# Four float32 products a trip turned into three rounded products each, with a rest part made on VectorE

**Profiler page.** One profiled execution on the slowest core, in us unless ns is written; L12 is line 12 of the kernel. 1 busy time (PEld: TensorE's weight loads), 2 busy tenths in 40 slices (PEclk: granted clock), 3 DMA queues, 4 the chain that ended last, 5 costly groups with the idle time before them and its releaser, 6 DMA issues.

```text
span 4300.2 us, 84942 instructions
## 1 busy us (share of the span) xinstructions
PE 4039.5 (94%) x29620; PEld 3727.0 (87%) x29620; DVE 3842.1 (89%) x7400; ACT 3530.7 (82%) x5191; POOL 3240.4 (75%) x3713
## 2 busy tenths in 40 slices
PE   1999979999999999999999999999999998888888
PEld 0666759999999999999999999999999998888888
DVE  5788749999999999999999999999999999888888
ACT  5333249999998999999899999989999999888887
POOL 3677778888888888888888888888888884444444
PEclk8999979999999999999999999999999999999999
DMA  8455432222223222222322222232222222000000
GB/s 293 127 162 154 115 117 82 80 76 79 81 74 103 80 79 76 80 81 74 103 79 80 75 81 80 75 101 80 80 75 80 80 75 66 1 1 1 1 1 25
DMA packets 219556, 349.45 MB, mean 81 GB/s; under 512 B 77837, under 2 KB 155558, under 8 KB 219142
## 3 DMA queue, kind: packets, MB, share of 16 engines
q0 software_dynamic: 82496, 224.47, 18.0%
q1 hardware_dynamic: 125983, 92.31, 7.9%
q10 hardware_dynamic: 10663, 27.24, 1.8%
HBM read 304.96 MB, written 38.91 MB: 80 GB/s over the span
## 4 chain that ended last, share of the span: by engine, by line
PE 74%; DVE 17%; ACT 4%; POOL 2%; DMA 2%; issue 1%; ACTq 0%; DVEq 0%; SPq 0%; POOLq 0%
PE MM L1364 38%; PE AGG L1272 12%; PE TR L1356 12%; DVE st L1098 5%; DVE T L1121 4%; DVE v_low L1134 4%; PE XB L1284 4%; PE MM L1314 3%; ACT T L710 3%; PE TR L1272 1%; POOL gat_even L515 1%; PE MM L1321 1%; PE XB L1278 1%; DVE ve L1103 1%; DMA gat_odd<-xn_d,src_cur 1%
## 5 line engine op out<-in xcount | busy, mean ns | idle before, releaser
L515 POOL DMA_INDIRECT gat_even<-xn_d,src_cur x1513 | 1520.6, 1005 | 408.2 <-issue 349.4
L1364 PE MATMUL MM<-w_high,v_high 128*125 128x256 f32 x6000 | 1745.9, 291 | 0.0
L1364 PE MATMUL MM<-w_high,v_low 128*125 128x256 f32 x6000 | 1683.8, 281 | 0.0
L1364 PE MATMUL MM<-w_low,v_high 128*125 128x256 f32 x6000 | 1679.7, 280 | 0.0
L725 ACT ACTIVATE T<-T,sh,rs 125x256 f32<-125x256 f32 x2102 | 1111.8, 595 | 22.1 <-DVE sh L1108 21.6
L1364 PEld LDWEIGHTS MM<-w_high,v_high 128*125 128x125 f32 x6000 | 1115.7, 186 | 0.0
L1364 PEld LDWEIGHTS MM<-w_low,v_high 128*125 128x125 f32 x6000 | 1115.5, 186 | 0.0
L1364 PEld LDWEIGHTS MM<-w_high,v_low 128*125 128x125 f32 x6000 | 1112.3, 185 | 0.0
L1121 DVE SCALAR_TENSOR_TENSOR T<-T,MM 125x1024 f32<-125x1024 f32 x725 | 884.3, 1220 | 222.2 <-ACT T L710 219.3
L1098 DVE BATCH_NORM_STATS2 st<-T 125x6 f32<-125x512 f32 x1500 | 992.8, 705 | 0.2 <-ACT T L720 0.2
L498 POOL TENSOR_TENSOR rs<-ve,minus_half 125x4 f32<-125x4 f32 x755 | 789.2, 1045 | 150.2 <-DVE ve L1103 142.9
(11 more groups left out here) (181 smaller groups left out, 2593.5 us busy)
## 6 DMA issues: line engine op xcount, KB each, us to landing
gat_even<-xn_d,src_cur POOLq DMA_INDIRECT x1513, 2.8
g_u<-gen_d SPq DMA_DIRECT2D x100, 125.0 KB
g_x<-in_x SPq DMA_DIRECT2D x100, 125.0 KB
a_x<-in_x SPq DMA_DIRECT2D x24, 512.0 KB, 6.5
xn_d<-a_x ACTq DMA_DIRECT2D x24, 512.0 KB, 5.8
x_cur<-x_d SPq DMA_DIRECT2D x25, 448.0 KB
out_rows<-x_cur SPq DMA_DIRECT2D x25, 448.0 KB
a_x<-xn_d ACTq DMA_DIRECT2D x20, 512.0 KB, 4.1
```

The source lines that it names most:

```text
L515: pool.indirect_dma_start(gat[gathered_in(j)][c][:], None, xn_d, bass.IndirectOffsetOnAxis(ap=src_cur[j % 2][:, c:c + 1], axis=0)).then_in ...
L1364: last = mm(MM[b][0:R, t // 2, t % 2 * D:(t % 2 + 1) * D], rows_, w, start=k == 0, stop=k == len(products) - 1)
```

**Starting point.**

- median of 3 runs: 4299.61 us (4299.41 to 4301.06)
- profiled execution, its own time: 4302.26 us
- span of the profile: 4300.2 us
- busy over the span: PE 94%, PEld 87%, DVE 89%, ACT 82%, POOL 75%
- 1400 to 2400 us, busy: PE 993.13 us, DVE 946.56 us, ACT 912.34 us, POOL 847.17 us
- granted clock in that stretch: 1.00
- the product lines (L1284): 224 records of 378 ns for w_agg, 224 for w_mix from 1400 to 3500 us

**Computes.**

```python
xn = _layernorm(x, axis=-1)
# gnn: support = xn @ W_gnn; msgs = support[src] * edge_weight[:, None]
#      relu(segment_sum(msgs, dst))
# mix: linear attention with 4 heads over all nodes, out @ wo.T + bo
x = x + gnn(xn) + mix(xn)
h = _layernorm(x, axis=-1)
for _ in range(30):                       # ffn
    h = h + 0.01 * jnp.tanh(h)
    h = h * jax.nn.sigmoid(h)
    h = _layernorm(h, ln_w, ln_b)
    h = h @ W.T + b                       # 256 x 256
x = x + h
```

**Change tried.** Each of the four products of a trip reads its transposed tile as two fp32r tiles: xb_high, which ScalarE writes where it wrote xb_t, and xb_low, which VectorE makes from XB and xb_high. The weights w_agg and w_mix are split once, ahead of the trips. The product is then six fp32r matmuls in place of two float32 ones. The products outside the trips stay as they were.

```diff
--- before.py
+++ after.py
@@ -189,6 +189,10 @@
         w_plus = sb("w_plus", [128, 2, D])
         w_high = sb("w_high", [128, 2, D], F32R)
         w_low = sb("w_low", [128, 2, D], F32R)
+        agg_high = sb("agg_high", [128, 2, D], F32R)
+        agg_low = sb("agg_low", [128, 2, D], F32R)
+        mix_high = sb("mix_high", [128, 2, D], F32R)
+        mix_low = sb("mix_low", [128, 2, D], F32R)
         lnw_c = sb("lnw_c", [128, 2])
         lnb_c = sb("lnb_c", [128, 2])
         lnb_b = sb("lnb_b", [128, 2, 128])
@@ -250,6 +254,8 @@
         x_r = sb("x_r", [128, D])
         g_out = [sb(f"g_out{e}", [128, D]) for e in range(2)]
         xb_t = sb("xb_t", [128, 2, R])
+        xb_high = sb("xb_high", [128, 2, R], F32R)
+        xb_low = sb("xb_low", [128, 2, R], F32R)
         x_n = sb("x_n", [128, D])
         x_1 = sb("x_1", [128, D])
         x_st = sb("x_st", [128, 6])
@@ -671,10 +677,10 @@
             with act.Fori(0, n_zero) as i:
                 act.dma_start(rows(gen_d, i * 2, 2), zeros[0:R]).then_inc(S("zeroed"), 16)
 
-            def xb_copy(v, raised):
+            def xb_copy(v, raised, to):
 
                 act.wait_ge(S("xb_transposed"), v + 1)
-                nc.scalar.activation(xb_t[:].rearrange("p b r -> p (b r)"), XB[:, 0:2 * R], ACT.Copy, bias=1.0 if raised else 0.0).then_inc(S("xb_copied"), 1)
+                nc.scalar.activation(to[:].rearrange("p b r -> p (b r)"), XB[:, 0:2 * R], ACT.Copy, bias=1.0 if raised else 0.0).then_inc(S("xb_copied"), 1)
 
             def x_copy(i, use):
                 act.wait_ge(S("x_summed"), i)
@@ -775,7 +781,7 @@
                 if s + 2 < K_TILES:
                     k_square(s + 2)
                 for j in tiles_at(s, TRANSPOSE_LAG):
-                    xb_copy(j, False)
+                    xb_copy(j, False, xb_t)
                 for q in range(QUADS):
                     if s == QUAD_STEP[q] - 1:
                         early_copy(q)
@@ -815,13 +821,13 @@
                     if not (last and s + 2 >= SLOTS):
                         norm(n + 2, (s + 2) % QUADS, BY_ACT[xx])
                     if xx and s == X_AT[0]:
-                        xb_copy(xb_use(t, 0), True)
+                        xb_copy(xb_use(t, 0), True, xb_high)
                     if xx and s == B_TAIL + 1:
-                        xb_copy(xb_use(t, 1), False)
+                        xb_copy(xb_use(t, 1), False, xb_high)
                     if xx and s == X_AT[1]:
-                        xb_copy(xb_use(t, 2), True)
+                        xb_copy(xb_use(t, 2), True, xb_high)
                     if g and s == A_TAIL + 1:
-                        xb_copy(xb_use(t, 3), False)
+                        xb_copy(xb_use(t, 3), False, xb_high)
                     if end and s + QUADS >= SLOTS:
                         if not last:
                             q = s % QUADS
@@ -922,6 +928,8 @@
                     link(v.scalar_tensor_tensor(out=w_plus[:, b, :], in0=c_row[:], scalar=1.0 / D, in1=w_ffn[:, b, :], op0=ALU.mult, op1=ALU.add))
                 link(v.tensor_copy(w_high[:], w_plus[:]))
                 link(v.tensor_tensor(w_low[:], w_plus[:], w_high[:], ALU.subtract))
+                link(v.tensor_copy(agg_high[:], w_agg[:]))
+                link(v.tensor_tensor(agg_low[:], w_agg[:], agg_high[:], ALU.subtract))
                 v.memset(p_t[:, 21:22], 0.0).then_inc(S("w_ffn_ready"), 1)
             def a_bn(g):
 
@@ -1074,6 +1082,9 @@
                 link(v.tensor_tensor(bo_row[:], K_MM[0][:, 0:D], bo_row[:], ALU.subtract))
                 for b in range(2):
                     v.scalar_tensor_tensor(out=w_mix[:, b, :], in0=bo_row[:], scalar=-1.0 / D, in1=w_mix[:, b, :], op0=ALU.mult, op1=ALU.add).then_inc(S("mix_ready"), 1)
+                dve.wait_ge(S("mix_ready"), 2)
+                link(v.tensor_copy(mix_high[:], w_mix[:]))
+                v.tensor_tensor(mix_low[:], w_mix[:], mix_high[:], ALU.subtract).then_inc(S("mix_ready"), 1)
 
             def x_stats(i):
                 dve.wait_ge(S("x_summed"), i + 1)
@@ -1132,6 +1143,12 @@
 
                 dve.wait_ge(S("transposed_copied"), n + 1)
                 v.scalar_tensor_tensor(out=v_low[b][:], in0=TR[:, :, 0:4 * R], scalar=1.0, in1=v_high[b][:], op0=ALU.add, op1=ALU.subtract).then_inc(S("low_ready"), 1)
+
+            def xb_rest(use, raised):
+
+                dve.wait_ge(S("xb_copied"), use + 1)
+                v.scalar_tensor_tensor(out=xb_low[:].rearrange("p b r -> p (b r)"), in0=XB[:, 0:2 * R], scalar=1.0 if raised else 0.0,
+                                       in1=xb_high[:].rearrange("p b r -> p (b r)"), op0=ALU.add, op1=ALU.subtract).then_inc(S("xb_low_ready"), 1)
 
             def f_end(n, q, b, r):
 
@@ -1199,6 +1216,14 @@
                         f_stats(n + 3, (s + 3) % QUADS)
                     if not (last and s + 1 >= SLOTS):
                         f_low(n + 1, 1 - b)
+                    if xx and s == X_AT[0] + 1:
+                        xb_rest(xb_use(t, 0), True)
+                    if xx and s == B_TAIL + 2:
+                        xb_rest(xb_use(t, 1), False)
+                    if xx and s == X_AT[1] + 1:
+                        xb_rest(xb_use(t, 2), True)
+                    if g and s == A_TAIL + 2:
+                        xb_rest(xb_use(t, 3), False)
                     if xx:
                         for c in chunks_at(s + SLOTS, HOT_LAG)[1]:
                             g_hot(t * 2 + (EARLY_G - 1), c)
@@ -1282,6 +1307,15 @@
                 pe.wait_ge(S("xb_copied"), use + 1)
                 for b in range(2):
                     last = mm(XB[0:R, 0:D], xb_t[:, b, :], w[:, b, :], start=b == 0, stop=b == 1)
+                last.then_inc(S("xb_multiplied"), 1)
+
+            def xb_multiply_split(high, low, use):
+                pe.wait_ge(S("mix_ready"), 3)
+                pe.wait_ge(S("xb_copied"), use + 1)
+                pe.wait_ge(S("xb_low_ready"), use - (EARLY_G - 2))
+                products = [(part[:, b, :], w[:, b, :]) for b in range(2) for part, w in ((xb_high, high), (xb_high, low), (xb_low, high))]
+                for k, (part, w) in enumerate(products):
+                    last = mm(XB[0:R, 0:D], part, w, start=k == 0, stop=k == len(products) - 1)
                 last.then_inc(S("xb_multiplied"), 1)
 
             def g_transpose(j, read, value):
@@ -1444,11 +1478,11 @@
                     f_multiply(n, b, r * QUADS + (s - 2) - (SLOTS - QUADS) + 1 if last and s - 2 >= SLOTS - QUADS else None)
                     if xx:
                         if s == X_AT[0] + 1:
-                            xb_multiply(w_mix, xb_use(t, 0))
+                            xb_multiply_split(mix_high, mix_low, xb_use(t, 0))
                         if s == B_TAIL + 2:
-                            xb_multiply(w_agg, xb_use(t, 1))
+                            xb_multiply_split(agg_high, agg_low, xb_use(t, 1))
                         if s == X_AT[1] + 1:
-                            xb_multiply(w_mix, xb_use(t, 2))
+                            xb_multiply_split(mix_high, mix_low, xb_use(t, 2))
                         if s == X_AT[0]:
                             x_transpose(t * 2, "g_done", t * 2 + (EARLY_G - 1))
                         if s == B_TAIL + 1:
@@ -1459,7 +1493,7 @@
                             g_chunk(t * 2 + (EARLY_G - 1), c)
                     if g:
                         if s == A_TAIL + 2:
-                            xb_multiply(w_agg, xb_use(t, 3))
+                            xb_multiply_split(agg_high, agg_low, xb_use(t, 3))
                         if s == A_TAIL + 1:
                             g_transpose(t * 2 + EARLY_G, "attention_copied", t * 2 + 2)
                         first_tile, second_tile = chunks_at(s, MUL_LAG)
```

**Forecast.** It took TensorE, almost never idle in the trips, as the bound: 0.94 us lag less 0.15 us saved, times 159, adds 125 us, less about 10 us returned, giving 4414 us, 8 times in 10 between 4365 and 4445.

**Effect.** New time over old: 1.0331, so slower.

The changed kernel takes 4442.97 us (median of 8 runs, 4438.79 to 4446.26) against 4299.51 us for the kernel before in the same session (8 runs, 4298.56 to 4303.45). The ratio is 1.0331, with a 95% interval of 1.032 to 1.0342: slower by 143.5 us. The prediction was 4414 us, with a range of 4365 to 4445 us. The time lies in the range, 2 us from its upper end.

The account below looks back on a forecast made before the run.

Parts of the forecast that it names:

- The product gets shorter by 0.15 us: TensorE's products on XB: six rounded matmuls take about 0.71 us instead of 0.86 us, 0.15 us less per product.
- the 24 us of the sum: TensorE's products on XB: 0.15 us saved in each of 159, 24 us less if nothing else moves.
- VectorE ends v_low after TensorE's 24 matmuls, each time: VectorE's queue: v_low ends after TensorE could start the product; with the rest part the lag averages 0.94 us and returns.
- The rest part adds 0.35 us behind v_low: VectorE, behind v_low: one added operation of 250 columns per product, estimated at 0.4 us, 0.35 us past v_low's end.
- 0.79 us per product: TensorE, at each product on XB: 0.94 us lag less 0.15 us saved; 125 us over 159 products.
- the 10 us, a guess: TensorE's existing waits for v_low: about 10 us of the loss should come back there.
- Splitting the two weights: Done once: costs a few us at most, mostly beside other work.
- The strongest way to the other side: VectorE gains on TensorE after the first stall, waits vanish, giving 4276 us; chance of faster by over 0.2% 0.06.

**Why the prediction held, and by what it was short.**

**The main cause** is TensorE standing still in front of each of the four small products of a trip. VectorE makes the rest part (xb_low) behind v_low, the low part of the next quad, in its queue, and v_low itself ends 0.5 to 0.6 us after TensorE is through the 24 matmuls of the slot. The product, which before the change started at once and took 0.86 us, now starts 1.00 us late and takes 0.80 us. That is 0.94 us for each of 159 products, 149 us by this account, against 143.5 us measured (4299.5 to 4443.0 us). With the same operations, but the rest part made ahead of the statistics, TensorE doesn't wait and the kernel takes 4294.9 us.

**The product gets shorter by 0.15 us.** Right. With the six rounded matmuls and no wait for a rest part the product took 0.71 us against 0.86 us. Two float32 matmuls take 0.43 us each, a rounded one 0.12 us, a factor of 3.6. The Trainium skill, "FP8 and Floating Point Precision", section "TensorE Precision Notes", says that true FP32 is four passes through the array. If a rounded product is one pass, an estimate from that is a saving of a quarter; the trace agrees in direction, and the measured saving is a sixth. On the whole kernel it gave 15 us (4284.1 us), not the 24 us of the sum, as part of it turned into waits for v_low ahead of the transposes.

**VectorE ends v_low after TensorE's 24 matmuls, each time.** Right, and this is what the forecast rests on. Three slots of the trace before had given lags of 0.41, 0.81 and 0.54 us; the mean over 42 products is 0.58 us before the change (of 112 none was below 0.13 us), and 0.53 us over 41 after it. The lag doesn't die out when TensorE is held up, since VectorE's sum waits for the tanh of TensorE's last product and v_low stands behind that sum and the statistics. With nothing changed but TensorE waiting for v_low ahead of the four float32 products, the kernel took 4410.6 us. That is 111 us more (4299.4 us before) for a wait on data that the transposes need anyway, 1.73 us after the product's start.

**The rest part adds 0.35 us behind v_low.** Right: the operation lasts 0.41 us and ends 0.32 us after v_low (mean of 106). The Trainium skill, "VectorE: DVE Perf Modes", section "The TRN2 errata — SBUF-src ops pay a fixed extra latency per instruction", has a formula of (N + 151)/0.96 ns for the float32 addition of two tensors, measured at 512 and 2048 elements. Carried over to this operation and its 250 columns, it gives an estimate of 418 ns; the trace shows 408 ns.

**The sum was 0.79 us per product, and 0.94 us was measured.** This is the step that was mis-sized. The forecast took the product to start when the rest part ends and to take 0.71 us. In the trace it starts 0.15 us after that end, and takes 0.80 us, as the second matmul after a standstill doesn't follow at the usual 0.12 us but 0.20 us behind the first (mean of 106). With the float32 products made to wait the same thing shows: 0.94 us instead of 0.86. On 159 products the 0.15 us between 0.79 and 0.94 are 24 us, most of the 29 us between 4414 and 4443 us. The other term was the 10 us, a guess, that were to come back from TensorE's old waits for v_low: those in front of the transposes fell from 113.8 to 106.9 us over the span, by 7 us, and between the 149 us of the account and the 143.5 us measured lie 5.5 us. That 4443 us still lies in the range, 2 us from its end, is due to the width of the range: the mechanism was right, the price per product too low. Splitting the two weights cost nothing that shows: the first rest part starts 630.8 us into the span, and where only a like VectorE operation was added and no weight split, the first of these starts at 631.7 us.

**The strongest way to the other side**, that VectorE gains on TensorE behind the first stall and the waits vanish, did not happen: all 159 products waited for the rest part, 0.84 us each on average by the trace's wait line.

**VectorE's load is not the cause.** The prediction did not weigh it. A like operation of 0.41 us behind v_low in the same 159 places, which nobody waits for, left the kernel at 4299.6 us against 4299.4 us, although VectorE was already busy for 95% of the time from 1400 to 2400 us.

The parts nearly add up: 111 us for the wait on v_low, 15 us less for the products, so about 48 us for the rest part behind v_low, where 159 x 0.32 us are 51 us. That last part was not run by itself.

**What to carry to other kernels.**

Before an operation of a second engine is put into a product's path, look up in the timeline when that engine gets to it, not how long it lasts: against the kernel that leaves the rest part out (4284.1 us), 0.41 us of work cost 1.00 us a time behind v_low in VectorE's queue (4443.0 us), and 0.07 us a time ahead of the statistics (4294.9 us). Such a wait holds back everything behind it in the waiting engine's queue, even if the same data is awaited anyway, here 1.73 us later; look for a place where the awaited work is already done, such as ahead of the statistics here. The changed kernel also waits for the rest part ahead of all six matmuls, although only two of them read it; the other four, 4 x 0.118 = 0.47 us by an estimate from the unbroken rows, could go ahead of the wait. That was not run. A lag between two engines that are coupled by a loop (product, tanh, sum, statistics, low part) can come back in each slot, as it did here (0.58 us before, 0.53 us after), and is then multiplied by the number of products.

**What the runs showed of the hardware that was not expected.**

A standstill of TensorE costs more than the wait in the trace says. The product starts 0.15 us after the end of the operation it waits for, and takes 0.80 us instead of 0.71 us when rounded, 0.94 us instead of 0.86 us in float32, although the granted clock was 1.00 from 1400 to 2400 us in all these kernels. The wait line gives 0.84 us per product where the starts of the records give 1.00 us, since the modelled end of a matmul lies 0.16 us behind the start of the next one in an unbroken row.

The weight load stands still too and is not done ahead of the wait. In the product that started at 2004.50 us (kernel after), behind a rest part that ended at 2004.35 us, it starts only at 2004.47 us:

```profile
2004.47 0.18 PEld L1318 LDWEIGHTS XB<-mix_high,xb_high 128*125 128x125 f32 x1 [1.29 <-issue]
```

Over 106 products the 0.15 us are 0.12 us from the end of VectorE's operation to this load and 0.03 us from the load to the matmul. The slow step from the first matmul to the second, 0.20 us, is not peculiar to a standstill: behind the transposes of every slot the first two of the 24 matmuls also lie 0.20 us apart (418 times from 1400 to 3500 us before the change), although the first follows the last transpose by 0.03 us. Why is not shown.
